# Two graph attentions: the first head's values in quarters, the last source tiles by row tile, the last head emptied bank by bank

**Profiler page.** One profiled execution on the slowest core, in us unless ns is written; L12 is line 12 of the kernel. 1 busy time (PEld: TensorE's weight loads), 2 busy tenths in 40 slices (PEclk: granted clock), 3 DMA queues, 4 the chain that ended last, 5 costly groups with the idle time before them and its releaser, 6 DMA issues. The chain is left out here.

```text
span 1357.2 us, 42384 instructions
## 1 busy us (share of the span) xinstructions
PE 1253.0 (92%) x19442; PEld 979.4 (72%) x19442; DVE 953.0 (70%) x1257; ACT 816.3 (60%) x771; POOL 109.0 (8%) x101
## 2 busy tenths in 40 slices
PE   5995999999999979999699999995998978999998
PEld 3884999999999974667599999995454433444444
DVE  6757999999999978655898888875656595221111
ACT  4675999999999903554599898952565233000000
POOL 0000000000000014320000000002200240111100
PEclk9996999999999999999899999997999989999999
DMA  9854110111011011100101100104300000000111
GB/s 350 293 171 128 45 53 34 65 34 64 34 65 34 34 41 39 39 32 18 64 34 35 35 35 35 35 4 149 139 1 0 2 0 1 0 0 0 47 39 39
DMA packets 25529, 76.98 MB, mean 57 GB/s; under 512 B 2912, under 2 KB 5856, under 8 KB 20224
## 3 DMA queue, kind: packets, MB, share of 16 engines
q1 hardware_dynamic: 25360, 74.40, 15.4%
HBM read 61.61 MB, written 12.78 MB: 55 GB/s over the span
## 5 line engine op out<-in xcount | busy, mean ns | idle before, releaser
L551 ACT ACTIVATE neg<-abc,bc 128x2048 int8<-128x2048 f32 x282 | 536.5, 1989 | 1.7 <-DMA abc<-a_dram 0.9
L702 PE MATMUL att_ps<-pair,AT 128*128 128x66 f16 x4096 | 370.7, 192 | 12.6 <-DVE neg L608 12.4
L702 PEld LDWEIGHTS att_ps<-pair,AT 128*128 128x128 fp8e4 x4096 | 366.8, 98 | 15.3 <-issue 9.9
L704 PE MATMUL att_ps<-pair,neg 128*128 128x132 f16 x4096 | 371.1, 222 | 0.0
L704 PEld LDWEIGHTS att_ps<-pair,neg 128*128 128x128 fp8e4 x4096 | 368.2, 96 | 0.0
L698 PE MATMUL att_ps<-pair,pos 128*128 128x66 f16 x4096 | 263.3, 193 | 8.3 <-DVE pos L611 5.8
L698 PEld LDWEIGHTS att_ps<-pair,pos 128*128 128x128 fp8e3 (+1 forms) x4096 | 261.5, 97 | 9.7 <-issue 6.0
L698 PE MATMUL att_ps<-pair,neg 128*128 128x66 f16 x4096 | 263.3, 194 | 0.4 <-issue 0.4
L698 PEld LDWEIGHTS att_ps<-pair,neg 128*128 128x128 fp8e3 (+1 forms) x4096 | 261.5, 98 | 0.5 <-issue 0.5
L608 DVE TENSOR_TENSOR neg<-neg,AT 128x2048 int32<-128x2048 int32 (+1 forms) x104 | 220.4, 2120 | 0.3
L598 DVE TENSOR_SCALAR neg<-abc,bc 128x2048 uint8<-128x2048 f32 x102 | 129.2, 1279 | 0.0
(11 more groups left out here) (210 smaller groups left out, 1478.2 us busy)
## 6 DMA issues: line engine op xcount, KB each, us to landing
abc<-a_dram SPq DMA_DIRECT2D x24, 1024.0 KB, 4.8
abc<-in_adj SPq DMA_DIRECT2D x8, 1024.0 KB, 9.1
stage<-in_adj SPq DMA_DIRECT2D x8, 1024.0 KB, 8.6
X<-in_x SPq DMA_DIRECT2D x4, 1024.0 KB, 14.9
a_dram<-a SPq DMA_DIRECT2D x16, 256.0 KB, 8.1
x_dram<-x1b SPq DMA_DIRECT2D x16, 256.0 KB, 2.0
X<-x_dram SPq DMA_DIRECT2D x4, 1024.0 KB, 10.6
S<-a_dram SPq DMA_DIRECT2D x4, 1024.0 KB, 14.2
```

The lines of the kernel that those rows point to most:

```text
L551: last = act.activation(neg[:, c, :].bitcast(I8), abc[h % 2][:], ACT.Sign, bias=k.bc[:, 0, c, h:h + 1])
L702: pe.matmul(ps[:, bank, o:o + 2 * W], k.AT8[:, c, cols].bitcast(FP8), pair[b][:, c, 0].rearrange("p l w -> p (l w)"), start=first, stop=la ...
L704: last = pe.matmul(ps[:, bank, o:o + 4 * W], neg[:, c, cols].bitcast(FP8), pair[b][:, c, 1:3].rearrange("p s l w -> p (s l w)"), start=Fal ...
```

**Timings so far.**

| what | value |
|---|---|
| median of 3 runs | 1358.78 us (1357.91 to 1358.85) |
| profiled execution: time, span | 1358.98 us, 1357.2 us |
| TensorE matmul busy | 1253.0 us, 92% |
| VectorE busy | 953.0 us, 70% |
| ScalarE busy | 816.3 us, 60% |
| granted TensorE clock, mean | 0.971 |
| a mask on ScalarE (L551) | 282 of 1989 ns, 536.5 us |
| a mask on VectorE (L598) | 102 of 1279 ns, 129.2 us |
| AND of masks with the adjacency (L608) | 104 of 2120 ns, 220.4 us |
| emptying a bank (L619) | 144 of 513 ns, 64.0 us |

**Computes.**

```python
scores = score1[:, :, None] + score2[:, None, :]
scores = leaky_relu(scores, 0.2)
scores = scores + (1.0 - adj)[None] * MASK_VAL
attn = softmax(scores, axis=-1)
hidden = einsum('hij,jhd->ihd', attn, seq)
```

**Change tried.**

- `scale`, `hi` and `low` of head 0 are done in four quarters of four source tiles, and TensorE waits for a quarter at a time.
- In head 0 VectorE makes a mask in each group by a new table (6 of 16 masks in the first attention, 3 in the second, where it was 8 in both); ScalarE makes the rest. ScalarE, not VectorE, copies the mean in the second attention.
- The last four source tiles of every head of the first attention, and of the last head of the second, are taken with row tiles outside.
- The last head's banks are emptied and merged one by one, after the denominators of the other heads have been inverted; the next stage inverts one head.

```diff
--- before.py
+++ after.py
@@ -487,6 +487,15 @@
     BG = -(-NT // TB)
     LOW = LO[i]
     FIRST, G = 8, 4
+    QUARTERS = 4
+    QT = NT // QUARTERS
+
+    def whole(h):
+        return h + QUARTERS
+
+    def by_row(h):
+        last = 4 if i == 0 or h == H - 1 else 0
+        return [(c, t) for c in range(NT - last) for t in range(NT)] + [(c, t) for t in range(NT) for c in range(NT - last, NT)]
 
     def parts(h):
         return FIRST if h == 0 else G
@@ -496,7 +505,7 @@
 
     def tiles(h, g):
         n = NT // parts(h)
-        return n * g, n * g + k.on_dve[i][h % 2][g] if h else n * g + 1, n * (g + 1)
+        return n * g, n * g + (k.on_dve[i][h % 2][g] if h else k.first_on_dve[i][g]), n * (g + 1)
 
     with ExitStack() as ctx:
         sb, pb, sem = scope(nc, ctx)
@@ -511,7 +520,7 @@
 
         act_cmp, dve_cmp, cut, pos_made = (sem(f"{n}{i}") for n in ("act_cmp", "dve_cmp", "cut", "pos_made"))
         tile_used, rows_done = sem(f"tile_used{i}"), sem(f"rows_done{i}")
-        evicted, merged = sem(f"evicted{i}"), sem(f"merged{i}")
+        evicted, merged, den_made = sem(f"evicted{i}"), sem(f"merged{i}"), sem(f"den_made{i}")
         v_scaled, v_hi, v_lo, v_made, v_pad = (sem(f"{n}{i}") for n in ("v_scaled", "v_hi", "v_lo", "v_made", "v_pad"))
         block = ctx.enter_context(nc.Block())
 
@@ -537,10 +546,15 @@
         def _(act):
             def hi(h):
 
-                act.wait_ge(v_scaled, h + 1)
+                act.wait_ge(v_scaled, whole(h))
                 if h >= 2:
                     act.wait_ge(rows_done, BG * (h - 1))
                 act.activation(pair[h % 2][:, :, 0:S:S - 1, 0, :], vf[:], ACT.Copy, scale=1.0 / LOW).then_inc(v_hi, 1)
+
+            def hi_quarter(q):
+                act.wait_ge(v_scaled, q + 1)
+                ts = slice(QT * q, QT * q + QT)
+                act.activation(pair[0][:, ts, 0:S:S - 1, 0, :], vf[:, ts], ACT.Copy, scale=1.0 / LOW).then_inc(v_hi, 1)
 
             def compare(h, g):
                 _, c1, c2 = tiles(h, g)
@@ -554,9 +568,12 @@
             for h in range(H):
                 for g in range(parts(h)):
                     compare(h, g)
-                    if h == 0 and g == 0:
-                        hi(0)
-                    if g == (5 if h == 0 else 2) and h + 1 < H:
+                    if h == 0 and g < QUARTERS:
+                        hi_quarter(g)
+                    if h == 0 and g == 4 and split:
+                        act.wait_ge(k.mean[0], 1)
+                        act.activation(k.meanV[:], ps[:, 7, :], ACT.Copy).then_inc(k.mean[1], 1)
+                    if g == (6 if h == 0 else 2) and h + 1 < H:
                         hi(h + 1)
 
         @block.vector
@@ -565,15 +582,35 @@
 
             def scale(h):
                 cols = k.cc[:, :, :, h].rearrange("p s t -> p t s")
-                if h:
-                    dve.wait_ge(v_lo, h)
+                dve.wait_ge(v_lo, whole(h - 1))
                 dve.tensor_tensor(vf[:, :, :, 0:DH], k.V[:, :, h * DH:(h + 1) * DH].unsqueeze(2).to_broadcast([P, NT, 2, DH]),
                                   cols.unsqueeze(3).to_broadcast([P, NT, 2, DH]), ALU.mult)
                 dve.tensor_copy(vf[:, :, :, DH], cols).then_inc(v_scaled, 1)
 
+            def scale_quarter(q):
+                ts = slice(QT * q, QT * q + QT)
+                cols = k.cc[:, :, ts, 0].rearrange("p s t -> p t s")
+                dve.tensor_tensor(vf[:, ts, :, 0:DH], k.V[:, ts, 0:DH].unsqueeze(2).to_broadcast([P, QT, 2, DH]),
+                                  cols.unsqueeze(3).to_broadcast([P, QT, 2, DH]), ALU.mult)
+                dve.tensor_copy(vf[:, ts, :, DH], cols).then_inc(v_scaled, 1)
+
+            def low_quarter(q):
+                p, v = pair[0][:, QT * q:QT * q + QT], vf[:, QT * q:QT * q + QT]
+                dve.wait_ge(v_hi, q + 1)
+                if split:
+                    p = p.rearrange("p t s l w -> p (t s) l w")
+                    dve.scalar_tensor_tensor(p[:, :, 1], p[:, :, 0], -LOW, v.rearrange("p t s w -> p (t s) w"), ALU.mult,
+                                             ALU.add).then_inc(v_lo, 1)
+                else:
+                    for s in range(2):
+                        last = dve.scalar_tensor_tensor(p[:, :, 2 * s, 1], p[:, :, 2 * s, 0], -LOW, v[:, :, s], ALU.mult, ALU.add)
+                    last.then_inc(v_lo, 1)
+                    dve.wait_ge(v_lo, q + 1)
+                    dve.tensor_scalar(p[:, :, 1], p[:, :, 0], -1.0, None, ALU.mult).then_inc(v_made, 1)
+
             def low(h):
                 p = pair[h % 2][:]
-                dve.wait_ge(v_hi, h + 1)
+                dve.wait_ge(v_hi, whole(h))
                 if split:
                     q = p.rearrange("p t s l w -> p (t s) l w")
                     dve.scalar_tensor_tensor(q[:, :, 1], q[:, :, 0], -LOW, vf[:].rearrange("p t s w -> p (t s) w"), ALU.mult,
@@ -582,7 +619,7 @@
                     for s in range(2):
                         last = dve.scalar_tensor_tensor(p[:, :, 2 * s, 1], p[:, :, 2 * s, 0], -LOW, vf[:, :, s], ALU.mult, ALU.add)
                     last.then_inc(v_lo, 1)
-                    dve.wait_ge(v_lo, h + 1)
+                    dve.wait_ge(v_lo, whole(h))
                     dve.tensor_scalar(p[:, :, 1], p[:, :, 0], -1.0, None, ALU.mult).then_inc(v_made, 1)
 
             made = {}
@@ -610,39 +647,50 @@
                     dve.wait_ge(cut, before(h) + g + 1)
                     dve.tensor_tensor(pos[:].bitcast(I32)[:, sl], nb[:, sl], at[:, sl], ALU.bitwise_xor).then_inc(pos_made, 1)
 
-            def evict(h):
-
+            def evict(h, b):
+                ts = slice(TB * b, min(TB * b + TB, NT))
+                n = ts.stop - ts.start
+                dve.wait_ge(rows_done, BG * h + b + 1)
+                dve.tensor_tensor(raw[:, ts],
+                                  ps[:, (BG * h + b) % 8, 0:n * CW_].rearrange("p (t s w) -> p t s w", t=n, s=SLOTS)[:, :, :, 0:W],
+                                  k.rc[:, ts, 0:4:4 // SLOTS, h].unsqueeze(3).to_broadcast([P, n, SLOTS, W]), ALU.mult).then_inc(evicted, 1)
+
+            def merge(h, ts, steps, banks):
+
+                dve.wait_ge(evicted, banks)
+                if not split:
+                    dve.tensor_tensor(raw[:, ts, 0:4:2], raw[:, ts, 0:4:2], raw[:, ts, 1:4:2], ALU.add).then_inc(merged, 1)
+                    dve.wait_ge(merged, steps)
+                dve.tensor_tensor(k.V[:, ts, h * DH:(h + 1) * DH], raw[:, ts, 0, 0:DH], raw[:, ts, S - 1, 0:DH], ALU.add)
+                dve.tensor_tensor(k.den[:, ts, h:h + 1], raw[:, ts, 0, DH:W], raw[:, ts, S - 1, DH:W], ALU.add).then_inc(den_made, 1)
+
+            def finish(h):
+
+                dve.wait_ge(den_made, h)
+                d = k.den[:, :, 0:h]
+                dve.reciprocal(d, d).then_inc(den_made, 1)
+                if split:
+                    dve.wait_ge(den_made, h + 1)
+                    dve.tensor_tensor(d, d, k.ecol[:, NT:2 * NT].unsqueeze(2).to_broadcast([P, NT, h]), ALU.mult)
                 for b in range(BG):
-                    ts = slice(TB * b, min(TB * b + TB, NT))
-                    n = ts.stop - ts.start
-                    dve.wait_ge(rows_done, BG * h + b + 1)
-                    dve.tensor_tensor(raw[:, ts],
-                                      ps[:, (BG * h + b) % 8, 0:n * CW_].rearrange("p (t s w) -> p t s w", t=n, s=SLOTS)[:, :, :, 0:W],
-                                      k.rc[:, ts, 0:4:4 // SLOTS, h].unsqueeze(3).to_broadcast([P, n, SLOTS, W]), ALU.mult).then_inc(evicted, 1)
-
-            def merge(h):
-
-                dve.wait_ge(evicted, BG * (h + 1))
-                if not split:
-                    dve.tensor_tensor(raw[:, :, 0:4:2], raw[:, :, 0:4:2], raw[:, :, 1:4:2], ALU.add).then_inc(merged, 1)
-                    dve.wait_ge(merged, h + 1)
-                dve.tensor_tensor(k.V[:, :, h * DH:(h + 1) * DH], raw[:, :, 0, 0:DH], raw[:, :, S - 1, 0:DH], ALU.add)
-                dve.tensor_tensor(k.den[:, :, h:h + 1], raw[:, :, 0, DH:W], raw[:, :, S - 1, DH:W], ALU.add)
+                    evict(h, b)
+                    if b:
+                        merge(h, slice(TB * b - TB, TB * b), h + b, BG * h + b)
+                merge(h, slice(TB * BG - TB, NT), h + BG, BG * H)
 
             if split:
                 dve.memset(vf[:, :, :, W:WP], 0.0).then_inc(v_pad, 1)
                 dve.wait_ge(v_pad, 1)
-                mean_done, mean_taken = k.mean
-            scale(0)
+            scale_quarter(0)
             compare(0, 0)
-            low(0)
             for g in range(1, FIRST):
+                if g < QUARTERS:
+                    scale_quarter(g)
                 cutting(0, g - 1)
+                if g <= QUARTERS:
+                    low_quarter(g - 1)
                 compare(0, g)
-                if g == 3 and split:
-                    dve.wait_ge(mean_done, 1)
-                    dve.tensor_copy(k.meanV[:], ps[:, 7, :]).then_inc(mean_taken, 1)
```

(32 more changed lines are left out.)

**After the run.** Faster: a run takes 0.68% less time than it did.

The changed kernel takes 1350.62 us (median of 4 runs, 1349.44 to 1352.14) against 1358.82 us for the kernel before in the same series: a ratio of 0.9932 with a 95% interval of 0.9908 to 0.9956, 8.2 us less. Its profiled execution took 1351.51 us, with a span of 1349.7 us at a mean granted clock of 0.971. Busy times hardly moved: matmuls 1256.7 us (1253.0 before), VectorE 948.8 us (953.0), ScalarE 830.4 us (816.3). None of this is a gain of 8 us, so the gain is in waits.

A forecast was written before the change was run, and what follows sets the result against it. The prediction took both attentions to be bound by TensorE once they run, with gaps at their starts and ends; 2.8 + 2.4 + 2.0 = 7.2 us gave 1351.8 us, range 1347.5 to 1356.0.

The forecast's parts named there:

- Between heads it can gain next to nothing: Between heads of the attentions: TensorE hardly waits there, so the change gains next to nothing.
- The ends: 2.8 and 2.0 us: Ends of both attentions: banks emptied earlier, one head left to invert; gains 2.8 us (first) and 2.0 us (second).
- The start of the second attention: 2.4 us: Start of the second attention: first mask 3.5 us sooner, second head's first masks set the pace, gain 2.4 us.
- The start of the first attention: nothing: Start of the first attention: TensorE some 1.8 us sooner but at half clock, masks needed 2.5 us sooner; nothing counted.
- slower outcome: First head's masks stall TensorE and source tiles freed late hold up later masks: 1362 us, chance of slower 0.05.
- The rival, 0.7 us a head: Source tiles 12 to 15 hold up later masks over fifteen heads; part of the slower case, 1362 us, chance 0.05.

**Why the prediction was right, and which of its steps was not.**

The forecast was 1351.8 us, a gain of 7.2; the kernel took 1350.62 us, 8.2 less than the kernel before. That the total came so close is in part luck: a gain left out and losses left out nearly cancelled.

**The main cause is that TensorE waits less for VectorE, directly or through the engines between them, at four places:** 2.9 and 1.9 us behind the last heads, 3.2 us at the start of the second attention, and 3.2 us in the middle heads of the first attention. By the first trace of the kernel before the span fell by 7.5 us, after losses of about 3.7 us elsewhere.

- *"Between heads it can gain next to nothing."* This step was wrong, by 3.2 us. The view of waits of the kernel before has 12.4 us in 15 waits of TensorE for masks in the first attention, the longest 9.8, and the prediction took the 2.6 us left for next to nothing. Nearly all of it was one short wait in each of 14 heads, a pause of 0.33 us by the starts of the products, and part of a circle. VectorE can empty a head's banks only when TensorE has ended them, all in the last 1.2 us of the head in source order, and it then needs 12.7 us of emptying, masks and merging until the AND for the next head's ninth source tile, which TensorE reached 0.33 us too early. With the last four source tiles taken by row tile (all four for one row tile, then all four for the next) the banks end one after another over 4.7 us, and the heads go from 23.20 to 22.97 us. With that order taken out of the changed kernel the heads took 23.20 us again and the kernel 3.8 us more; put alone into the kernel before, it made them 22.97 us and the kernel 3.1 us faster, by the ratios. The Trainium skill, in "Perfetto Trace Analysis", section "Optimization Strategy", says that the same gap repeated on the engine that should be saturated can mean that the next tile has no room in SBUF or PSUM. The trace agrees that the gap repeats, 0.3 us in each of 14 heads; its cause here was a mask that came late, because the head before ended its banks late.
- *The ends: 2.8 and 2.0 us.* Right. The time from TensorE's last product to the inverted denominators fell from 5.94 to 3.03 us, and at the second attention from 5.03 to 3.13 us. With both ends undone the kernel took 1355.68 us, a ratio to the kernel before of 0.9971 instead of 0.9932.
- *The start of the second attention: 2.4 us.* The mechanism was right. TensorE reaches its second head 3.2 us sooner after VectorE's first instruction for the factors (46.21 us instead of 49.44). VectorE's wait of 3.95 us for ScalarE before the second head's first AND shows that ScalarE's masks set the pace there, as forecast. The prediction put that head's masks at 694 instead of 696.6 us; counted from the factors they came 3.2 us sooner. Whether the term of 2.4 us was too small is less sure: the second head took 36.88 and 34.84 us in two traces of the kernel before, at mean clocks of 0.95 and 1.00, and 36.67 us in the changed kernel at 0.91. Counted to the third head, three traces with quarters and moved masks took 82.8 to 83.1 us from the factors and four without them 84.5 to 86.3, on average 2.4 us more. With the quarters, but five more masks on VectorE, the second head started 2.5 us later than in the changed kernel, so the quarters without the moved masks bring less than 1 us; the moved masks without the quarters were not tried.
- *The start of the first attention: nothing.* Right: TensorE began 1.9 us sooner, and the third head 0.4 us later. From its first product to about the start of the third head, TensorE's waits for VectorE grew from 0.4 to 2.4 us, and VectorE waited 1.9 us for ScalarE's masks before the second head's first AND. This is the stall that the prediction named for its slower outcome, but in two heads only. With the first head whole again the third head started at 174.46 us against 174.22.
- *Not foreseen: what is given back after the first attention.* TensorE came to the next stage's first products 5.7 us sooner, but its clock rose to 2.4 GHz only about 2.7 us sooner (the mean granted clock over these products fell from 0.68 to 0.57), so more of them ran at 1.2 GHz and they took 1.5 us longer. In another trace that resumed as soon they did not; this loss belongs to some executions. A further 1.7 us of that stage, a stretch at half clock that the first trace of before has not, is no work of the change: a second trace of the unchanged kernel has it too.
- *The rival, 0.7 us a head lost since the last four source tiles come free only at a head's end.* It did not come about: from 175 to 480 us, 13 heads, ScalarE waited once for a mask buffer, 0.9 us in all, and TensorE for no mask.

Open is how much of the whole time each part brings to better than 2 us: the intervals of the times, about 0.2% to either side, are as wide as the parts, and the split above rests on the traces.

**What to carry to other kernels.**

A wait of a few tenths of a microsecond that returns in every round is worth as much as the large one at the start: divide the total of a row of waits by its count before putting it down to a place, and multiply by the rounds. Where two engines wait for each other once a round, look at the order in which the first frees its buffers; spreading the ends of its banks over the last quarter of a round cost it 0.1 us a round here, let the other start early, and ended a wait of 0.33 us. Put such a price beside the wait before calling it small. Work behind the last product is shortened by doing all but the last piece before it.

**What the runs showed of the hardware that was not expected.**

- The granted clock moved the time of the same instructions by more than some parts of the change: four row tiles of the stage after the first attention took 23.2 us in one trace of the kernel before and 24.5 us in another, whose clock fell to half for 3.4 us. The times of the kernel before in one series went from 1358.11 to 1363.7 us.
- TensorE's last four source tiles by row tile, with four pairs of products in a row into the same part of a bank, took 1.456 us per 16 pairs of products in the changed kernel, against 1.429 us in source order: 0.027 us of 1.43, by the starts of the products, the mean of 13 heads. Over the four source tiles of a head that is 0.1 us, about a third of the wait that the order ended. Why they take longer was not looked into.
